# Query rows in two PSUM banks that they share with the index products

## The diff under test

Two banks, `tile_bank0` and `tile_bank1`, take the place of `q_ps` and `find_ps`. The query rows of tile n lie in columns 0 to 255 of bank n % 2; the index products of tile n lie in columns from 256 on of bank (n + 1) % 2. `q_of_rows(n)` waits until the tile two before is read (`2 * n - 2`) rather than the tile before (`2 * n`). TensorE makes four tiles' indices ahead of the loop rather than five, the fifth inside tile 0, and waits once, ahead of the loop, until these four are read.

```diff
-        q_ps, find_ps = (s.ps(n, [128, 512]) for n in ("q_ps", "find_ps"))
+        tile_banks = [s.ps(f"tile_bank{i}", [128, 512]) for i in range(2)]
...
-        where_ps = find_ps[:, 0:2 * L + 1]
-        local_ps = find_ps[:, 64:192]
+        q_ps = [b[:, 0:F] for b in tile_banks]
+        where_ps, local_ps = ([tile_banks[(n + 1 - AHEAD) % 2][:, at:at + size] for n in range(2)]
+                              for at, size in ((F, 2 * L + 1), (F + 64, 128)))
...
             def q_of_rows(n):
                 pe.wait_ge(q_in[n % 3], 16 * (n // 3 + 1))
                 pe.wait_ge(spread_ready, n + 1)
-                wait(pe, q_read, 2 * n)
-                pe.matmul(q_ps[:, 0:F], spread[n % 6][:, :], q_win[n % 3][:, :], start=True, stop=True).then_inc(q_ready, 1)
+                wait(pe, q_read, 2 * n - 2)
+                pe.matmul(q_ps[n % 2], spread[n % 6][:, :], q_win[n % 3][:, :], start=True, stop=True).then_inc(q_ready, 1)
...
-            for n in range(AHEAD + 1):
+            for n in range(AHEAD):
                 find(n)
...
+            pe.wait_ge(find_read, AHEAD)
             q_of_rows(0)
             for n in range(TILES + 1):
                 for c in range(4):
                     mix_first(n, c)
                     if c == 1 and n + 1 < TILES:
                         q_of_rows(n + 1)
-                    if c == 2 and n > 0 and n + AHEAD < TILES:
+                    if c == 2 and n + AHEAD < TILES:
                         find(n + AHEAD)
                     mix_last(n, c)
```

More of the change, by code:

```diff
@@ L838, in settle @@
                 dve.wait_ge(found, n + 1)
-                dve.tensor_scalar(t.nneg[:, n + 1:n + 2], where_ps[:, 2 * L:2 * L + 1], t.pcol[:, :], float(128 * n),
+                dve.tensor_scalar(t.nneg[:, n + 1:n + 2], where_ps[n % 2][:, 2 * L:2 * L + 1], t.pcol[:, :], float(128 * n),
                                   ALU.subtract, ALU.subtract).then_inc(placed, 1)
-                dve.tensor_copy(idx[n % 6][:, :], where_ps[:, 0:L]).then_inc(idx_ready, 1)
-                dve.scalar_tensor_tensor(spread[n % 6][:, :], local_ps, t.pcol[:, :], t.iota[:, :], ALU.add, ALU.is_equal
+                dve.tensor_copy(idx[n % 6][:, :], where_ps[n % 2][:, 0:L]).then_inc(idx_ready, 1)
+                dve.scalar_tensor_tensor(spread[n % 6][:, :], local_ps[n % 2], t.pcol[:, :], t.iota[:, :], ALU.add, ALU.is_equal
                                          ).then_inc(spread_ready, 1)
                 dve.wait_ge(placed, n + 1)
-                dve.tensor_scalar(foreign[n % 6][:, :], where_ps[:, L:2 * L], t.nneg[:, n + 1:n + 2], 0.0, ALU.add, ALU.not_equal
+                dve.tensor_scalar(foreign[n % 6][:, :], where_ps[n % 2][:, L:2 * L], t.nneg[:, n + 1:n + 2], 0.0, ALU.add, ALU.not_equal
                                   ).then_inc(find_read, 1)
@@ L852, in times_q @@
                 wait(dve, reduced, 2 * n + half - 1)
-                dve.tensor_tensor(prod[half][:, :, :], ring[:, n % RING, at, 0:F], bcast(q_ps[:, 0:F].unsqueeze(1), 128, L // 2, F),
+                dve.tensor_tensor(prod[half][:, :, :], ring[:, n % RING, at, 0:F], bcast(q_ps[n % 2].unsqueeze(1), 128, L // 2, F),
                                   ALU.mult).then_inc(q_read, 1)
@@ L1190, in find @@
                 wait(pe, find_read, n)
-                pe.matmul(where_ps, later[n % 2][:, :], blocks[n % NBUF][:, 0:T3C], start=True, stop=False)
-                pe.matmul(where_ps, later[n % 2][:, :], blocks[n % NBUF][:, T3C:2 * T3C], start=False, stop=True)
-                pe.matmul(local_ps, beside[:, :], later[n % 2][:, :], start=True, stop=True).then_inc(found, 1)
+                pe.matmul(where_ps[n % 2], later[n % 2][:, :], blocks[n % NBUF][:, 0:T3C], start=True, stop=False)
+                pe.matmul(where_ps[n % 2], later[n % 2][:, :], blocks[n % NBUF][:, T3C:2 * T3C], start=False, stop=True)
+                pe.matmul(local_ps[n % 2], beside[:, :], later[n % 2][:, :], start=True, stop=True).then_inc(found, 1)
             def q_of_rows(n):
```

## The computation

```python
q = (feat @ Wq).reshape(N, H, D); k = (feat_c @ Wk)...; v = (feat_c @ Wv)...
e = jnp.einsum('ehd,ehd->eh', k[src], q[dst]) / jnp.sqrt(jnp.float32(H * D))
ex = jnp.exp(e - emax[dst]); a = ex / denom[dst]      # softmax over the edges of one dst
ft2 = jax.ops.segment_sum(v[src] * a[..., None], dst, num_segments=N)
...
y = A * einsum('bhni,bhnj,bhije->bhne', qn, qn, kv_mod) + ...   # the mix, independent of the edges
```

## Where the time went without the edit

| | |
|---|---|
| time, median of three runs | 2467.51 us (2451.65 to 2468.40) |
| profiled execution: its time, its span | 2462.49 us, 2460.6 us |
| busy over the span | PE 1878.1, VectorE (DVE) 1869.1, ScalarE (ACT) 1383.5, GpSimd (POOL) 1349.0 us |
| busy from 400 to 600 us, in the edge stage | PE 153.78, DVE 184.18, ACT 123.11, POOL 149.28 us of 200 |
| the same from 1200 to 1400 us | PE 152.85, DVE 181.38, ACT 131.89, POOL 148.66 us of 200 |
| DMA engines, mean busy share in these two stretches | 0.70, 0.72 |
| granted TensorE clock in these two stretches | 0.85, 0.86 |

### Its profile

The page is one execution under the profiler, slowest core; times in us unless marked ns, Lnnn a source line. Parts: engine busy times, 40 slices in busy tenths (PEclk is TensorE's granted clock), DMA queues, the critical chain, the costliest instruction groups (busy, mean ns, idle before and its releaser), DMA issues. The chain is left out here.

```text
span 2460.6 us, 43048 instructions
## 1 busy us (share of the span) xinstructions
PE 1878.1 (76%) x12159; PEld 1300.4 (53%) x12159; DVE 1869.1 (76%) x4076; ACT 1383.5 (56%) x4345; POOL 1349.0 (55%) x1281
## 2 busy tenths in 40 slices
PE   6667777777777577777877873158799939999996
PEld 3322222222222465665656652033588839999996
DVE  6488989999898998988989989725599964444442
ACT  1145656656566365666667665458655425555553
POOL 0077777777777776777777777348200003444442
PEclk9878988879888597888888886569899969999998
DMA  8577777667676666777777777456201173222223
GB/s 231 157 213 215 216 210 209 203 205 207 202 215 197 206 188 209 220 213 206 212 209 222 210 215 218 133 156 175 60 23 32 33 247 98 37 36 36 36 36 74
DMA packets 213154, 395.07 MB, mean 161 GB/s; under 512 B 45987, under 2 KB 140274, under 8 KB 212896
## 3 DMA queue, kind: packets, MB, share of 16 engines
q0 software_dynamic: 91392, 278.99, 40.1%
q1 hardware_dynamic: 98002, 91.87, 12.4%
q10 hardware_dynamic: 23566, 22.00, 2.8%
HBM read 347.29 MB, written 48.65 MB: 161 GB/s over the span
## 5 line engine op out<-in xcount | busy, mean ns | idle before, releaser
L792 POOL DMA_INDIRECT ring<-kv_tab,idx x1008 | 1073.5, 1065 | 486.2 <-issue 413.4
L1109 ACT ACTIVATE val<-ring,val 128x64 f32<-128x64 f32 x2016 | 529.2, 336 | 64.7 <-DVE part L900 60.0
L1199 PE MATMUL q_ps<-q_win,spread 128*128 128x256 f32 x252 | 109.3, 524 | 281.5 <-DVE prod L853 281.5
L853 DVE TENSOR_TENSOR prod<-ring,q_ps 128x1024 f32<-128x1024 f32 x252 | 299.3, 1210 | 9.1 <-DMA ring<-kv_tab,idx 8.8
L860 DVE TENSOR_REDUCE score<-prod 128x16 f32<-128x1024 f32 x252 | 298.3, 1207 | 0.0
L2116 POOL DMA_INDIRECT x_sum<-e_yw,to_row x56 | 124.8, 2229 | 227.0 <-DVE e_yw L2142 211.4
L889 DVE TENSOR_TENSOR val<-val 128x1040 f32<-128x1040 f32 x126 | 156.2, 1240 | 104.3 <-ACT val L1109 103.4
L2101 POOL DMA_INDIRECT xr<-rows,from_row x56 | 55.8, 996 | 293.0 <-issue 290.3
L2191 PE MATMUL e_h<-e_xT,e_now 128*128 128x128 f32 x1792 | 211.0, 276 | 6.9 <-DVE e_now L2132 6.9
L1199 PEld LDWEIGHTS q_ps<-q_win,spread 128*128 128x128 f32 x252 | 48.1, 234 | 307.1 <-issue 306.0
L2191 PEld LDWEIGHTS e_h<-e_xT,e_now 128*128 128x128 f32 x1792 | 206.2, 193 | 7.4 <-DVE e_now L2132 7.3
(11 more groups left out here) (416 smaller groups left out, 4767.1 us busy)
## 6 DMA issues: line engine op xcount, KB each, us to landing
loaded<-parts SPq DMA_DIRECT2D x150, 130.0 KB, 2.2
e_w_all<-L_ffn_W SPq DMA_DIRECT2D x16, 1024.0 KB, 12.8
parts<-part ACTq DMA_DIRECT2D x126, 130.0 KB
q_win<-q_tab SPq DMA_DIRECT2D x126, 128.0 KB, 3.5
ring<-kv_tab,idx POOLq DMA_INDIRECT x1008
kv_tab<-kv_t SPq DMA_DIRECT2D x25, 224.0 KB
xn_buf<-x SPq DMA_DIRECT2D x25, 125.0 KB
xn_buf<-xn_dram SPq DMA_DIRECT2D x5, 625.0 KB
```

Source lines behind the costliest of these rows:

```text
L792: pool.indirect_dma_start(out=ring[:, n % RING, e, :], out_offset=None, in_=t.kv_tab, in_offset=bass.IndirectOffsetOnAxis(ap=idx[n % 6][:, ...
L853: dve.tensor_tensor(prod[half][:, :, :], ring[:, n % RING, at, 0:F], bcast(q_ps[:, 0:F].unsqueeze(1), 128, L // 2, F), ALU.mult).then_inc( ...
L1109: one = act.activation(val[n % 2][:, e, h, 0:DG], ring[:, n % RING, e, F + h * DG:F + (h + 1) * DG], ACT.Copy, scale=val[n % 2][:, e, h, D ...
L1199: pe.matmul(q_ps[:, 0:F], spread[n % 6][:, :], q_win[n % 3][:, :], start=True, stop=True).then_inc(q_ready, 1)
```

## Measured

The edit saved 2.2% of the run time.

The changed kernel takes 2405.16 us (median of 9 runs, 2401.53 to 2415.0); the kernel before takes 2461.41 us over 10 runs, the three of the front among them. The ratio is 0.9778, with a 95% interval of 0.9758 to 0.9799, so the kernel is 2.0 to 2.4% faster. The profiled execution of after took 2396.31 us, with a span of 2394.5 us, against 2462.49 and 2460.6 us before.

The account below looks back on a forecast made before the run. VectorE, busy some 182 of every 200 us, and GpSimd's gathers, about 1371 us at their own pace, were taken as near their limit. About half the fold's 103.4 us plus small waits made 50: 2467.5 - 50 = 2418 us, range 2385 to 2458.

Parts of the forecast that it names:

- TensorE's wait was not itself on the path: TensorE's 281.5 us at the query rows delays the mix pieces behind it, so ScalarE, and through it VectorE's fold.
- wait mainly for VectorE's folds: ScalarE, after the change: with TensorE a tile further ahead, its remaining waits should be mainly for VectorE's folds; no size given.
- Half of the fold's 103.4 us: VectorE's wait for ScalarE at the fold: about half of 103.4 us should go, as some tiles carry extra ScalarE steps.
- these small waits: VectorE's small waits for TensorE, counted with half the fold's wait in the 50 us gain; no size of their own.
- The cap: GpSimd's gathers: its own pace of about 1371 us, against 1443.5 us taken, caps the gain at about 73 us.
- TensorE may run a tile ahead: TensorE's order: two banks let it run a tile further ahead, removing its 281.5 us wait at the query rows.
- The rival: ScalarE's lateness is its own; TensorE's freed 2.2 us become waits for ScalarE's squares; time near 2460 us; within 1%: 0.28.
- The price of 2475 us: The rival's worse case in the edge stage: denser traffic lengthens the gathers and the time becomes 2475 us.

## Afterwards

### Why the prediction was right

The forecast was 2418 us, 50 us less than before, within 2385 to 2458; measured were 2405.16 us, 56 us less than the 2461.41 us of the longer series of before.

**The main cause.** Before, TensorE stood 281.5 us in all at the query rows, since their one bank was still being read, and pieces of the mix stood behind them in its order. ScalarE got these pieces late, so it weighed the value slots late, and VectorE, the busiest engine of the stage, waited 103.4 us at the fold. With the changed kernel's banks kept and only the old wait put back the kernel took 2461.11 us, ratio 0.9996 (0.9972 to 1.0019) to before, with 276.3 us and 104.9 us for those two waits. So the gain hangs on TensorE no longer stopping there, and nothing that can be measured hangs on where the data lie.

**Which wait mattered.** The forecast held that TensorE's wait was not itself on the path, because VectorE hardly waited before the product that reads the bank (9.1 us), but reached VectorE through ScalarE. That held: 281.5 us of TensorE's wait became 30.0 us, ScalarE's wait for TensorE's mix products in `bank_f` fell from 294.6 to 110.0 us, and the fold's wait for ScalarE from 103.4 to 8.5 us, for a gain of 56 us. In one place that was followed, TensorE stood 2.45 us and the fold then waited 3.02 us; the same piece after the change left 0.77 us. The forecast had ScalarE then wait mainly for VectorE's folds; it waits for VectorE indeed, but most for the input of the exponentials (135.2 us, 42.5 us before) and less for the folds' result (81.1 us, 60.0 us before).

**Sizes.** Half of the fold's 103.4 us was expected to go, since some tiles carry extra steps of ScalarE; all but 8.5 us went. This term was mis-sized: ScalarE had room enough, also in tiles with extra steps, once TensorE's pieces came in time. VectorE's other waits, for the mix and its projections (17.6 us), went too. Together that is some 112 us. The forecast's sum had no room for these small waits either: half of 103.4 us is 51.7 us already, and with them it still said 50.

**The cap.** The forecast put GpSimd's own pace at 1371 us for all gathers and the gain at 73 us at most, less for VectorE then waiting for gathers. Measured: 1383.0 us from first to last gather, of them 7.0 us in waits for ScalarE, and 61.0 us of VectorE's time now spent waiting for gathers, against 8.8 us. That this is the bound now, and was none before, was shown by gathering seven rows of eight: 70 us faster with the change (2335.57 us), no measurable difference without it (2456.23 us beside 2459.11 us). So the number came out near in part by luck: what the waits gave was taken at 50 us and was 112 us, what the gathers took back was named but not put into the sum and was 52 us, and the two misses cancelled. What was no luck is that the forecast named the bound of 73 us, read rightly, as its reason to take no more.

**What the forecast did not see.** It said that with two banks TensorE may run a tile ahead, as if the bank were needed. The kernel before, with its one bank and the query rows made two pieces later in TensorE's order, took 2405.06 us, the same. What was needed was that the mix pieces seldom stand behind a wait for VectorE's products (51.4 us of it was left there), and the bank was one of two ways to that.

**The rival.** The forecast named as the strongest way to no gain that TensorE would just wait for ScalarE's squares instead. Such waits did appear: before the products into `bank_f` in the second half of the mix TensorE idles 61.0 us for ScalarE, 29.9 us before. They were not the limit: with seven of eight gathers they still came to 58.1 us, and the kernel took 70 us less. The price of 2475 us that the forecast gave for slower gathers came from no row, and nothing like it was seen.

The Trainium skill, "Perfetto Trace Analysis", section "Optimization Strategy", says that a gap that keeps repeating on the engine that should be saturated can mean that SBUF or PSUM is too small for the next tile. The trace agrees in part: the repeated gap was there (101 times, 281.5 us), and for want of a free PSUM bank, but on TensorE, not on VectorE, the nearly saturated engine, whose gap named ScalarE; and moving one call later left 51.4 us of it with no more PSUM. The Trainium skill, "PSUM — Partial Sum Buffer", section "PSUM bank collisions raise a hardware error", says that a write of TensorE and a read of another engine in one bank and the same quadrant at the same time is an error and is not held back by the chip. By that rule the wait could not have been dropped with one bank; no run here tried it.

### What to carry to other kernels

In a kernel where every engine runs one fixed order, look not only at who waits before the saturated engine's operations, but at what stands behind each long wait on the others: a wait of an engine with time to spare is passed on, by whatever follows it in its order, to the engine that has none. Before a buffer is doubled for such a wait, try the waiting instruction later in the order; here both gave 2405 us, and one of them changes a single line. The later place must still be early enough for the reader: here VectorE showed no wait for the query rows. Bound the gain by the next engine's own pace (its stretch less its waits for others): that number, 1371 us against 1443.5, bounded the gain at 73 us, where the wait removed was 281.5 us and the gain 56 us.

### What the runs showed of the hardware

The gathers hardly slowed down as the stage became denser. One took 1065 ns in the mean before and 1069 ns after (1074 ns with one bank and later query rows), while VectorE's busy share from 1200 to 1400 us rose from 181.38 to 190.22 us of 200 and the DMA engines' from 0.72 to 0.76. The longer gathers that the forecast feared did not come.

The granted clock of TensorE, as a share of full speed, was a little higher without the stops: 0.853 in the mean over the span before, 0.864 after, 0.85 with the old wait put back. Over the stretch of VectorE's products it was 0.81, 0.83 and 0.80, and TensorE was busy there for 1046.0 us before and 1004.9 us after, with the same products. All these means lie between the two levels of 1.2 and 2.4 GHz, and single stretches go both ways (0.85 to 0.89 from 400 to 600 us, 0.86 to 0.84 from 1200 to 1400 us).

Clock and time also go together within one kernel: the 19 executions of the kernel before that stand beside the experiments run from 2472.28 us at 0.843 to 2444.77 us at 0.862, some 9 us for each 0.01 by a straight line through them. The changed kernel's executions and these 19 differ by 0.012 in their mean clock (0.864 and 0.851), so by an estimate from this line the clock could go with some 12 us of the 56. Which of the two is the cause is not shown, as no run changed the clock alone. It is not the main part: at the same mean clock of 0.856 the kernel before took 2461.29 and 2462.04 us, and with its query rows made two pieces later 2404.91 and 2407.72 us.
